# A recommender layer stack: the two half blocks get columns of their own, own rows queue behind the rooms, places of works moved

## The diff under test

Parts 0 and 1 use columns 0 to 511 and 512 to 1023 of the rooms and of `own`, with a set of semaphores for each. Part 1's loads have no earlier reader in their columns. Part 1's first factors are read from `own` itself, as part 0's were, and no longer from a copy in PSUM. Part 2's own and partner rows are listed behind all rooms, T and L of part 1; from part 4 on the own rows are listed behind all rooms, T and L of the part before. The transposes of parts 2 and 3 come earlier (place 18 for 22, 21 for 23), those of parts 4 to 8 later (places 4 to 6 for 0 and 1); the gathers of part 2 stand 440 columns apart for 680, and those of later parts within 16 tiles for 24. The split tiles go from 60 to 47. The places of the other works move by a few tiles.

```diff
+LANE = [b if b < HALVES else None for b in range(PARTS)]
+COLS = [slice(TOK_OF[b] * b, TOK_OF[b] * (b + 1)) if b < HALVES else slice(0, TOK) for b in range(PARTS)]
...
-DVE_LOW = {-1: [], 0: [8, 22], 1: [5], 2: [4, 5, 10, 16, 17, 22], 3: [5, 11, 16, 21, 22, 23, 24], 4: [5, 11, 17, 23], 5: [5, 6, 21, 24], 6: [4, 5, 7, 9, 17, 24], 7: [5, 7, 16, 24], 8: [2, 3, 4, 5, 6]}
-POOL_LOW = {-1: [], 0: [], 1: [7, 10], 2: [8], 3: [3, 10, 17], 4: [6, 9, 22], 5: [17, 22], 6: [6, 8, 11, 16, 21], 7: [4, 11, 12, 17, 23], 8: []}
+DVE_LOW = {-1: [], 0: [1, 8], 1: [5], 2: [4, 5, 6, 10, 17, 21], 3: [5, 17, 22], 4: [2, 5, 17, 22], 5: [5, 10], 6: [5, 22], 7: [2, 5], 8: [3, 4, 5, 6]}
+POOL_LOW = {-1: [], 0: [], 1: [], 2: [9], 3: [6, 12], 4: [12], 5: [6, 22, 23], 6: [6, 9, 12, 17, 21, 23], 7: [3, 4, 10, 16, 17, 23, 24], 8: [2]}
...
-T_PE_AT = {0: 22, 1: 23, 2: 1, 3: 1, 4: 1, 5: 0, 6: 1}
-T_ACT_AT = {0: 24, 1: 25, 2: 5, 3: 4, 4: 4, 5: 2, 6: 2}
+T_PE_AT = {0: 18, 1: 21, 2: 5, 3: 6, 4: 6, 5: 6, 6: 4}
+T_ACT_AT = {0: 18, 1: 24, 2: 8, 3: 8, 4: 7, 5: 7, 6: 6}
...
-GATHER_COLUMNS = 680
+GATHER_COLUMNS = 440
 PACED = 3
-GATHER_PLACE = 3
-GATHER_TILES = 24
-
-T1_PE, T1_ACT = (-1, 5), (0, 0)
-OWN_AT = {0: (12, 16), 1: (7, 16), 2: (9, 16), 3: (8, 16), 4: (8, 16), 5: (8, 16), 6: (12, 15), 7: (10, 17)}
...
+GATHER_PLACE = 4
+GATHER_TILES = 16
+
+T1_PE, T1_ACT = (-1, 3), (-1, 4)
+OWN_AT = {0: (9, 12), 1: (5, 16), 2: (9, 16), 3: (11, 16), 4: (10, 16), 5: (8, 18), 6: (12, 15), 7: (7, 15)}
...
@@ def loads_of(j):
+    if j == 0:
+        return x + [('T', 1, 0), ('L', 1, 0), ('O', 2, 0), ('P', 2, 0)]
...
     if j + 2 < WRITES_ON_ACT:
-        return x[:2] + [('T', j + 1, 0), ('L', j + 1, 0)] + x[2:] + own + partners
-    return write + x[:2] + own + [('T', j + 1, 0), ('L', j + 1, 0)] + x[2:] + partners
+        write = []
+    return write + x[:2] + [('T', j + 1, 0), ('L', j + 1, 0)] + x[2:] + own + partners
...
@@ the waits ahead of a load of own rows
-                    if b == 1:
-                        own_wait(sp, s_z, LAST_X[0] + 1)
-                    else:
-                        own_wait(sp, s_own, OWNS * (b - 1))
-                    own_wait(sp, s_sq, b)
+                    if b == HALVES:
+                        own_wait(sp, s_z, LAST_X[HALVES - 1] + 1)
+                    if b > HALVES:
+                        own_wait(sp, s_own, OWNS * (b - HALVES))
+                    if b >= HALVES:
+                        own_wait(sp, s_sq, b)
...
@@ the first factor of a layer-1 product
-                    by = p_x[0:r, cols] if b else own[0:r, a, cols]
+                    by = own[0:r, a, COLS[b]] if b < HALVES else p_x[0:r, cols]
```

More of the change, by code:

```diff
@@ L109 @@
 FIRST_TILES = [A_TILES[:7] + [('l', LAST), ('t', TAIL)] + A_TILES[7:]] + [A_TILES[:4] + [('l', LAST), ('t', TAIL)] + A_TILES[4:]] * (PARTS - 1)
-X_AT = {0: [14, 15, 16, 18, 19, 21], 1: [13, 14, 15, 17, 19, 20], 2: [13, 14, 15, 18, 19, 20], 3: [13, 14, 15, 18, 19, 20], 4: [13, 14, 15, 18, 19, 20], 5: [13, 14, 15, 18, 19, 20], 6: [13, 14, 15, 18, 19, 20], 7: [13, 14, 15, 18, 19, 20]}
-DVE_LOW = {-1: [], 0: [8, 22], 1: [5], 2: [4, 5, 10, 16, 17, 22], 3: [5, 11, 16, 21, 22, 23, 24], 4: [5, 11, 17, 23], 5: [5, 6, 21, 24], 6: [4, 5, 7, 9, 17, 24], 7: [5, 7, 16, 24], 8: [2, 3, 4, 5, 6]}
@@ L113 @@
-POOL_LOW = {-1: [], 0: [], 1: [7, 10], 2: [8], 3: [3, 10, 17], 4: [6, 9, 22], 5: [17, 22], 6: [6, 8, 11, 16, 21], 7: [4, 11, 12, 17, 23], 8: []}
+X_AT = {0: [15, 16, 17, 19, 20, 21], 1: [13, 14, 16, 18, 19, 20], 2: [13, 14, 15, 18, 19, 20], 3: [13, 14, 15, 18, 19, 20], 4: [14, 15, 16, 19, 20, 21], 5: [14, 15, 16, 19, 20, 21], 6: [13, 14, 15, 18, 19, 20], 7: [13, 14, 15, 18, 19, 20]}
+DVE_LOW = {-1: [], 0: [1, 8], 1: [5], 2: [4, 5, 6, 10, 17, 21], 3: [5, 17, 22], 4: [2, 5, 17, 22], 5: [5, 10], 6: [5, 22], 7: [2, 5], 8: [3, 4, 5, 6]}
@@ L134 @@
+OWN_AT = {0: (9, 12), 1: (5, 16), 2: (9, 16), 3: (11, 16), 4: (10, 16), 5: (8, 18), 6: (12, 15), 7: (7, 15)}
+SQ_ACT_AT = {0: 11, 1: 14, 2: 11, 3: 18, 4: 11, 5: 17, 6: 15, 7: 15}
+SQ_DVE_AT = {0: 12, 1: 15, 2: 17, 3: 19, 4: 18, 5: 19, 6: 18, 7: 16}
+HI_AT = {0: 22, 1: 22, 2: 23, 3: 23, 4: 23, 5: 23, 6: 23, 7: 25}
+N_AT = {0: 24, 1: 23, 2: 24, 3: 23, 4: 24, 5: 24, 6: 25, 7: 25}
+HI_SUM_AT = {0: 24, 1: 24, 2: 24, 3: 25, 4: 24, 5: 25, 6: 23, 7: 25}
 H2_PLACE = 0
-H2_SUM_PLACE = 9
-SWAP_AT = {0: (0, 2, 8, 8), 1: (2, 4, 6, 8), 2: (2, 4, 6, 6), 3: (2, 3, 6, 8), 4: (2, 3, 6, 6), 5: (0, 3, 6, 8), 6: (1, 2, 6, 6), 7: (2, 4, 6, 8), 8: (9, 9, 9, 9)}
+H2_SUM_PLACE = 8
@@ L137 @@
+SWAP_AT = {0: (0, 3, 8, 8), 1: (2, 3, 6, 8), 2: (1, 5, 5, 8), 3: (0, 4, 5, 8), 4: (3, 4, 6, 7), 5: (2, 4, 5, 8), 6: (2, 3, 3, 6), 7: (4, 4, 6, 8), 8: (9, 9, 9, 9)}
 LOW_BEHIND = 1
@@ L140 @@
 END = [(8, 16), (8, 5), (8, 15), (8, 16), (8, 16), (8, 16)]
-D1 = [(6, 3), (6, 4), (7, 3), (7, 4)]
-D1B = [(6, 6), (6, 7), (7, 6), (7, 7)]
+D1 = [(6, 6), (6, 7), (7, 3), (7, 4)]
+D1B = [(6, 8), (6, 9), (7, 6), (7, 7)]
 D1S = [(6, 12), (6, 14), (7, 14), (7, 14)]
@@ L247, in rooms_of @@
     return [range(at, end) for at, end in groups_of(b) if at == t][0] if what == 'X' else [room_of(what, t)]
-LANDED, BEFORE, _sum, _held = {}, {}, [0] * ROOMS, [None] * ROOMS
+LANDED, BEFORE = {}, {}
+_sum = [[0] * ROOMS for _ in range(HALVES)]
+_held = [[None] * ROOMS for _ in range(HALVES)]
 for _load in LOADS:
@@ L254 @@
         continue
-    _rooms = rooms_of(*_load)
-    _sum[_rooms[0]] += 16 * {'X': 4, 'L': 2, 'T': 1, 'P': 4}[_load[0]]
-    BEFORE[_load] = sorted({last_reader(_held[r], r) for r in _rooms if _held[r]})
+    _rooms, _b = rooms_of(*_load), _load[1]
+    _lanes = range(HALVES) if LANE[_b] is None else [_b]
+    _sum[_lanes[0]][_rooms[0]] += 16 * {'X': 4, 'L': 2, 'T': 1, 'P': 4}[_load[0]]
+    BEFORE[_load] = sorted({last_reader(_held[lane][r], r) for r in _rooms for lane in _lanes if _held[lane][r]})
     for r in _rooms:
-        LANDED[_load[0], _load[1], r] = _rooms[0], _sum[_rooms[0]]
-        _held[r] = _load
+        LANDED[_load[0], _b, r] = _lanes[0], _rooms[0], _sum[_lanes[0]][_rooms[0]]
+        for lane in _lanes:
+            _held[lane][r] = _load
 OWN_PIECES = 4
@@ L384, in build @@
         s_xs = sem("s_xs")
-        s_room = [sem(f"s_room{r}") for r in range(ROOMS)]
+        s_room = [[sem(f"s_room{r}_{lane}") for r in range(ROOMS)] for lane in range(HALVES)]
         s_own_in = [sem(f"s_own_in{a}") for a in range(OWNS)]
+        s_own_second = sem("s_own_second")
         s_own = sem("s_own")
@@ L435, in z_of @@
             if kind == 'x':
-                return rooms[0:rows_of(s), room_of('P', t - PARTNERS), cols]
-            return rooms[:, room_of({'b': 'X', 'l': 'L', 't': 'T'}[kind], t if kind == 'b' else 0), cols]
+                return rooms[0:rows_of(s), room_of('P', t - PARTNERS), COLS[b]]
+            return rooms[:, room_of({'b': 'X', 'l': 'L', 't': 'T'}[kind], t if kind == 'b' else 0), COLS[b]]
         def high_of(s):
@@ L497, in build @@
         SQ_DVE, SQ_ACT = behind(SQ_DVE_AT, (-1, 3)), behind(SQ_ACT_AT, (-1, 2))
-        OWN_ACT = [behind({j: at[a] for j, at in OWN_AT.items()}) for a in range(OWNS)]
+        OWN_ACT = [behind({j: at[a] for j, at in OWN_AT.items() if j + 1 >= HALVES}) for a in range(OWNS)]
         SWAP_ACT = [{j: (j, at[c]) for j, at in SWAP_AT.items()} for c in range(4)]
@@ L550, in rows_at, with own_landed @@
             return bass.AP(xs.tensor, xs_at(b, row), [[step * TOK_OF[b], n], [by * TOK_OF[b], times], [1, TOK_OF[b]]])
+        def own_landed(b, a):
+            if b == 0:
+                return s_own_in[a], 16 * OWN_PIECES
+            if b == 1:
+                return s_own_second, 16 * OWN_PIECES
+            return s_own_in[0], 16 * OWN_PIECES * b
         def load_own(eng, b, first=0, times=OWNS):
-            cols, ops = slice(0, TOK_OF[b]), slice(first, first + times)
+            cols, ops, count = COLS[b], slice(first, first + times), own_landed(b, first)[0]
             for g in range(3):
                 eng.dma_start(own[FIELDS * g:FIELDS * (g + 1), ops, cols],
-                              rows_at(b, SHIFT * first, 1, FIELDS, SHIFT, times)).then_inc(s_own_in[first], 16)
+                              rows_at(b, SHIFT * first, 1, FIELDS, SHIFT, times)).then_inc(count, 16)
             eng.dma_start(own[SQ_ROWS:, ops, cols], rows_at(b, OWN[first][SQ_ROWS], 2, EXTRA, OWN[1][SQ_ROWS] - OWN[0][SQ_ROWS],
-                                                            times)).then_inc(s_own_in[first], 16)
+                                                            times)).then_inc(count, 16)
         def load_partners(eng, b, first=0, times=PARTNERS):
-            cols, at, count = slice(0, TOK_OF[b]), slice(QUADS + first, QUADS + first + times), s_room[QUADS + first]
+            cols, at, count = COLS[b], slice(QUADS + first, QUADS + first + times), s_room[LANE[b] or 0][QUADS + first]
             for g in range(3):
@@ L572, in load_quads @@
             for c in range(4):
-                eng.dma_start(rooms[QUAD * c:QUAD * (c + 1), at:end, 0:TOK_OF[b]],
```

(45 more changed lines are left out.)

## The program it belongs to

```python
e = emb_table[feat_index]                      # 512 x 39 x 16
flat = e.reshape(512, -1)
linear_part = flat @ linear_w + linear_b
x0 = e
h1 = relu(einsum('bhd,bmd,ohm->bod', x0, x0, conv_w1) + conv_b1[None, :, None])
nxt, hi1 = split(h1, 2, axis=1)                # 64 + 64 maps
h2 = relu(einsum('bhd,bmd,ohm->bod', nxt, x0, conv_w2) + conv_b2[None, :, None])
res = concatenate([hi1, h2], axis=1).sum(axis=2)
y = relu(bn(flat @ deep_w1 + deep_b1))
y = relu(bn(y @ deep_w2 + deep_b2))
return concatenate([linear_part, res, y], axis=1) @ out_w + out_b
```

## Where the time went without the edit

| what | value |
|---|---|
| median of 3 runs (lowest to highest) | 509.29 (506.89 to 515.74) |
| profiled execution, its own time | 506.01 |
| profiled execution, span | 504.2 |
| busy over the span: PE, DVE, ACT, POOL | 410.8, 346.0, 199.7, 214.9 |
| 40 to 60: PE busy, DVE busy, granted clock, DMA share | 16.50, 10.36, 0.91, 0.76 |
| 60 to 80 | 12.89, 14.22, 0.96, 0.94 |
| 80 to 100 | 13.55, 5.43, 0.79, 0.83 |
| 100 to 120 | 17.69, 13.05, 0.91, 0.68 |
| 120 to 160 | 29.35, 26.46, 0.92, 0.92 |
| 400 to 440 | 40.00, 31.57, 1.00, 0.67 |

### One profiled run, no edit

How to read it: one execution, slowest core, us unless ns; L and a number is a source line. 1 busy time by engine, 2 the same in 40 slices (tenths; PEclk the granted TensorE clock), 3 DMA queues, 4 the chain that set the end, 5 groups by cost and what they waited for, 6 DMA issues and landing times. The chain is left out here.

```text
span 504.2 us, 4151 instructions
## 1 busy us (share of the span) xinstructions
PE 410.8 (81%) x1054; PEld 200.5 (40%) x1054; DVE 346.0 (69%) x361; ACT 199.7 (40%) x267; POOL 214.9 (43%) x187
## 2 busy tenths in 40 slices
PE   0037787496987985999798969997999999999996
PEld 0013333132533532455354525453555445545432
DVE  1324584185937835999569767884899777879595
ACT  1203232304452443347531643164543645573421
POOL 4777777573067242578273670280233013110000
PEclk9998998789898995999798989998999999999999
DMA  8288789859788899689876997499718984694000
GB/s 173 20 169 185 125 162 144 164 77 232 179 198 99 162 205 215 129 161 203 186 147 121 196 210 161 109 200 216 164 42 183 208 197 96 159 206 102 1 1 0
DMA packets 45820, 74.45 MB, mean 148 GB/s; under 512 B 20613, under 2 KB 27548, under 8 KB 45726
## 3 DMA queue, kind: packets, MB, share of 16 engines
q1 hardware_dynamic: 35487, 70.64, 63.4%
q0 software_dynamic: 5120, 1.32, 7.7%
q10 hardware_dynamic: 5189, 2.23, 2.2%
HBM read 72.28 MB, written 1.87 MB: 147 GB/s over the span
## 5 line engine op out<-in xcount | busy, mean ns | idle before, releaser
L707 POOL DMA_INDIRECT G<-in_emb,idx_all x160 | 166.5, 1041 | 55.2 <-issue 44.5
L945 PE MATMUL p_h<-zr,w2s 128*128 128x512 f32 x224 | 112.5, 650 | 13.4 <-ACT h2s L1171 8.9
L819 DVE TENSOR_TENSOR zr<-p_n,rooms 128x1024 f32<-128x1024 f32 (+1 forms) x81 | 86.3, 1100 | 30.3 <-ACT p_n L1149 14.7
L819 DVE TENSOR_TENSOR rooms<-p_sw,rooms 128x1024 f32<-128x1024 f32 (+1 forms) x81 | 85.5, 1094 | 16.8 <-ACT p_sw L1160 16.5
L945 PE MATMUL p_h<-rooms,w2s 128*128 128x512 f32 x186 | 89.6, 615 | 5.9 <-DVE rooms L819 5.9
L1125 ACT ACTIVATE zh<-rooms 128x1024 fp32r<-128x1024 f32 (+1 forms) x43 | 44.0, 1025 | 84.7 <-DVE rooms L819 84.2
L945 PEld LDWEIGHTS p_h<-zr,w2s 128*128 128x128 f32 x224 | 45.9, 211 | 69.4 <-issue 45.1
L945 PE MATMUL p_n<-zr,w1s 117*128 117x512 f32 (+2 forms) x96 | 51.3, 686 | 23.9 <-DVE zr L819 23.9
L715 POOL TENSOR_TENSOR zl<-rooms,zh 128x1024 fp32r<-128x1024 f32 x12 | 28.5, 2379 | 89.2 <-ACT zh L1125 89.2
L945 PE MATMUL p_h<-zh,w2l 128*128 128x512 f32 x115 | 52.0, 530 | 8.3 <-ACT zh L1125 6.0
L715 POOL TENSOR_TENSOR zl<-zr,zh 128x1024 fp32r<-128x1024 f32 (+1 forms) x9 | 19.2, 2129 | 85.0 <-ACT zh L1125 85.0
(11 more groups left out here) (96 smaller groups left out, 347.7 us busy)
## 6 DMA issues: line engine op xcount, KB each, us to landing
rooms<-xs_scratch SPq DMA_DIRECT2D x128, 256.0 KB, 7.6
rooms<-xs_scratch SPq DMA_DIRECT2D x21, 468.0 KB
rooms<-xs_scratch SPq DMA_DIRECT2D x52, 128.0 KB, 4.3
own<-xs_scratch SPq DMA_DIRECT2D x21, 312.0 KB
rooms<-xs_scratch SPq DMA_DIRECT2D x7, 512.0 KB
G<-in_emb,idx_all POOLq DMA_INDIRECT x160
rooms<-xs_scratch SPq DMA_DIRECT2D x8, 192.0 KB, 6.2
w2s<-in_w SPq DMA_DIRECT2D x8, 144.0 KB
```

Source lines behind the costliest of these rows:

```text
L707: nc.gpsimd.indirect_dma_start(G[:, b % 2, DIM * f:DIM * (f + 1)], None, emb[:, :], bass.IndirectOffsetOnAxis(index_of(b, f), 0)).then_inc ...
L819: nc.vector.tensor_tensor(z_of(s), by, x, ALU.mult).then_inc(s_z, 1)
L945: return nc.tensor.matmul(acc[:, BANK * c:BANK * (c + 1)], w, x[:, BANK * c:BANK * (c + 1)], start=start, stop=stop)
```

## On the chip

The edit saved 4.1% of the run time.

The changed kernel took 487.24 us (median of 10 runs, 484.6 to 491.27), against 509.0 us (504.97 to 515.74) before: a ratio of 0.959 with an interval of 0.9545 to 0.9636. It is faster by 21.8 us. A ratio and its interval leave out the profiled execution and every run over 1.5% above its kernel's fastest, so they need not be the quotient of the medians.

A forecast was written before the change was run, and what follows sets the result against it. The prediction took VectorE's three idle times at the two half blocks at the start, 20.2 us together, as the delays to remove: 5.9 + 7 - 2 = 11 us off 509.3, about 498 us, range 488 to 509.

The forecast's parts named there:

- The chance of 0.52 for faster by over 2%: Whole kernel: faster by over 2% was given 0.52, within 2% 0.42, slower by over 2% 0.06.
- The first idle time of VectorE: At the start, before the second half block's layer 1: the 5.92 us wait for partner rows goes, 5.9 us gained.
- the next two stops: VectorE's 8.04 us for swapped copies and 6.25 us for the first full block's partner rows; half of 14.3, 7 us, gained.
- own rows come 10 us earlier: First full block: rooms no longer wait and transposes come four tiles earlier, so own and partner rows issue some 10 us earlier.
- The 13 us forecast for the start: Gain counted at the two half blocks: 5.9 us of the first idle time and 7 us of the next two.
- Later own rows behind the rooms: Later blocks: own rows stand behind the rooms; with places moved, 2 us lost.
- Thirteen fewer split tiles: 512 columns cost TensorE 1.30 us unsplit, 1.34 split: nearly nothing gained or lost; VectorE and ScalarE lose work off the path.
- The strongest way to the other side: Six full blocks behind the first: late own rows hold ScalarE at its own copy while swapped copies wait; 520 us.
- the 24 us feared: Loss if late own rows cost 4 us in each of six full blocks, against 13 gained.

## Afterwards

### Why the prediction was right about the direction and not about the place

The main cause of the measured 4.1% is the order of the loads: T and L, the rooms that two early products of each full group need, no longer queue behind the next part's own rows. It is the one part of the change that moved the time both when it was taken out of the changed kernel and when it was put into the kernel before, and it accounts for nearly half of the gain. Putting the own rows back ahead of them in the changed kernel, and nothing else, took it from 487.24 to 497.05 us (ratios to the kernel before 0.959 and 0.980, intervals clear of each other), 9.8 of the 21.8 us, and VectorE's waits at these two products from 1.5 to 15.0 us. Moving the own rows behind them in the kernel before, with the transposes also placed later, took 510.39 us to 499.35 us, and without the later transposes to 505.93 us (ratio 0.984, 0.973 to 0.996, by two runs).

How the vanished waits become time is seen in single profiled executions only. From part 3's to part 8's first layer-1 product, TensorE's idle time was 26.6 us before, 15.2 us in the changed kernel and 16.5 us with the own rows put back; its busy time was 240.3, 236.9 and 243.0 us, at a granted clock of 0.94, 0.97 and 0.95. So of the 7.4 us that the old order costs there, 1.3 us are idle time, and 6.1 us are busy time, for nearly the same instructions at a lower granted clock.

The other 10 to 12 us are not explained to the end. The three parts order, late transposes and new splits together, without columns of their own and the moved places, gave 502.51 us, ratio 0.985, and columns of their own alone 507.38 us, ratio 0.998. Which of the places carry the rest was not tried. With the 60 split tiles of before and their layer-1 places put back the changed kernel took 498.35 us, so they count there as much as the order does, and why is open.

- **The time: too little.** 498 us was forecast with 488 to 509, and 487.24 us measured, 0.8 us under the range. The chance of 0.52 for faster by over 2% was on the right side, but in part by luck: half or more of the gain that was counted, all of it at the start, did not come, and nearly half of the gain that came had been counted as a loss.
- **The first idle time of VectorE, 5.9 us before the second half block's layer 1, was to go whole.** It fell to 3.13 us. Its partner rows were issued 5.7 us earlier (49.64 us for 55.33 us), but used only 1.8 us earlier: the DMA engines, busy for 0.76 of the time from 40 to 60 us before, were now busy for all of it (1.00).
- **Half of the next two stops, 7 us, was to go because own rows come 10 us earlier.** They came 4.6 us earlier, and the two stops were 14.7 us for 14.3. The step took the own rows to be held by rooms that wait for readers; before as after, the sync engine's last wait ahead of them was for the write of that block's transposed rows (4.6 us before, 8.0 us after). And it missed what feeds that write: GpSimd issues its gathers one every 1.25 us almost without a break, the block's last one at 57.52 us, and it has landed only as the transposes begin at 65.47 us, so an earlier place alone cannot bring them further forward. The 13 us forecast for the start were 1.8 us between the two profiles, and some 6.8 us on the average of ten profiled kernels, four with the new start and six without.
- **Later own rows behind the rooms were to cost 2 us.** This is the step that failed, with the wrong sign: it gave about 10 us. The forecast asked only who waits for the own rows, and not what waits behind them. In part 3's group the products of L and T came 11.9 us after the issue of T's load with the own rows behind it, and 18.8 us after it with 1,016 KB of own rows in front.
- **Thirteen fewer split tiles were to leave TensorE's work the same, 1.30 us against 1.34 us for 512 columns.** By themselves they changed nothing (508.87 us, ratio 1.002), as forecast. But those mean lengths mix both clock levels and overlapping records: in the changed kernel's full-speed stretch four unsplit tiles of 1,024 columns started 1.73 us apart (331.35 to 338.29 us) and a split one took 1.40 us (326.28 to 327.68 us), so 13 fewer splits are an estimated 4.3 us more work for TensorE. In three pairs of profiled kernels that differ in the splits it was busy for 2.8, 4.1 and 3.0 us more with 47 than with 60, from part 3's to part 8's first layer-1 product. What pays for it when the rest is in place is open: with the 60 splits put back the changed kernel took 498.35 us (single runs from 490.0 to 502.84 us), but the order, the late transposes and the new splits together were no faster (502.51 us) than order and late transposes without them (499.35 us).
- **The strongest way to the other side, own rows landing late so that ScalarE holds up the swapped copies, 520 us,** did not come, though the own rows did land later: ScalarE's waits for them ahead of its own copy rose from 13.3 to 25.2 us in total, and VectorE's for swapped copies from 16.5 to 22.4 us. That is 5.9 us against the 24 us feared, and the order changed for five full blocks, not six. That TensorE had tiles left to work on meanwhile is argued, not shown.

The transposes had looked like a cause as well. In the kernel before TensorE stood 3.71, 4.22 and 3.73 us at three of them, two times for a gather and once for a product. With the late transposes alone these stops are gone, and yet the kernel took 507.08 us, ratio 0.998: TensorE's idle time from part 3's to part 8's first layer-1 product was 26.5 us, for 26.6 before. The idle time had moved to other places, above all behind T and L: at the split of T TensorE stood 2.68, 2.99, 3.89 and 2.54 us in four groups, where before it had stood 2.30 us in one.

### What to carry to other kernels

Order a DMA queue by who needs its data first: a megabyte that is wanted a group later, in front of a load that the next tiles wait for, cost 6.9 us from issue to use in the group timed here, and 13.5 us of VectorE's waits over the run. When an in-order engine stops at several places in a period, taking away one stop alone may give nothing, because the next one takes up the time; try the pair, and also take single parts out of the finished version. Before forecasting a gain at the start of a pipeline, follow its rows back to the slowest feeder, here the gathers at 1.25 us each, and look whether the DMA engines have room for loads that are issued earlier (here 0.92 to 1.00 busy).

### What the runs showed of the hardware

A short stop of TensorE cost more than its length. With own rows ahead of T and L in the changed kernel, the granted clock was 1.00 over the 7 us before a stop of 3.53 us, 0.67 over the 8 us that hold the stop, and 0.92 over the next 10 us; ten records of the dense layer took 5.04 us there against 4.46 us at the full clock. That group of tiles took 54.4 us, and 47.6 us with the own rows behind T and L. From part 3's to part 8's first layer-1 product that kernel had only 1.3 us more idle time than the changed one (16.5 against 15.2 us), but 6.1 us more busy time (243.0 against 236.9 us) for nearly the same instructions, one profiled execution of each. The loss of a wait is then to be looked for in the busy time too.
